# Causal attention: rows of the first quad loaded under the projection, ring buffers as tensors of their own, quads written out

### What does this kernel compute?

```python
def _L1_attn_ref(x, w_attn, b_attn, w_proj, b_proj):
    B, T, C, H = (4, 512, 256, 16)
    def pair_attention_mask(t):
        m = jnp.tril(jnp.ones((t, t), dtype=bool))
        odd = jnp.arange(1, t, 2)
        return m.at[odd, odd - 1].set(False)
    b, t, c = x.shape                      # here 4, 1024, 256
    hd = c // H                            # 16
    qkv = x @ w_attn.T + b_attn
    q, k, v = jnp.split(qkv, 3, axis=-1)
    ...
    scores = jnp.einsum('bhqd,bhkd->bhqk', q, k) * scale
    scores = jnp.where(pair_attention_mask(t), scores, -jnp.inf)
    w = jax.nn.softmax(scores, axis=-1)
    y = jnp.einsum('bhqk,bhkd->bhqd', w, v)
    y = y.transpose(0, 2, 1, 3).reshape(b, t, c)
    return y @ w_proj.T + b_proj
...
x = L0_attn_x
x = x + 0.5 * _L0_ffn_ref(_layernorm(x, axis=-1), ...)
x = x + _L0_attn_ref(_layernorm(x, axis=-1), ...)
x = x + 0.5 * _L0_ffn_ref(_layernorm(x, axis=-1), ...)
x = x + 0.5 * _L1_ffn_ref(_layernorm(x, axis=-1), ...)
x = x + _L1_attn_ref(_layernorm(x, axis=-1), ...)     # the part that the change touches
x = x + 0.5 * _L1_ffn_ref(_layernorm(x, axis=-1), ...)
return x
```

### What does the change do?

In the projection the DMA issues are written out group by group. Before the stores of group 3, the engine waits until the stores of groups 0 and 1 (batch 0) have landed; from then on it issues one of quad 0's 18 loads behind each pair of stores. For this `Qs`, `Ks`, `Qo` and `Ko` become three tensors each, of which the first is there during the projection; GpSimd fills its rows of ones at the projection's start, and the other two at the start of the quads. After the projection the loads of quad 1 alone are issued. On every engine the 16 quads are written out, with constants in place of registers; no loop is left there. TensorE's wait for the ones moves from the block's start to the first transposed scores of quads 0, 1 and 2.

```diff
                     add_picked(n)
 
 
-def project_qkv(ch, name, V, scratch):
+def project_qkv(ch, name, V, scratch, first_rows, ones_under):
 
 
 
...
             sem, ("proj", "biased", "part1", "part2", "part3", "v_turned", "v"))
         x_high, w_high, w_split = map(sem, ("x_high", "w_high", "w_split"))
         PASSES = ((0, 0), (0, 1), (1, 0))
+        FIRST_ROWS = 3
         written = [sem(f"written{m}") for m in range(NF)]
         with nc.Block() as block:
             def turns(eng, body):
...
 
             @block.sync
             def _(sp):
-                def step(g, b, u, end):
+                for g in range(GROUPS):
+                    b, u = g // 2, g % 2
+                    if g == FIRST_ROWS:
+                        for m in range(NF):
+                            sp.wait_ge(written[m], 32 * 2 + 32)
                     for m in range(4):
                         sp.wait_ge(p3_ok, g * 4 + m + 5)
                         for half in range(2):
                             quad = b * QUADS + 2 * (m % 2) + half
-                            dst = scratch[m // 2][bass.ds(quad, 1), :, :, u * GN:(u + 1) * GN]
+                            dst = scratch[m // 2][quad:quad + 1, :, :, u * GN:(u + 1) * GN]
                             sp.dma_start(dst.rearrange("q s p t -> p (q s) t"),
                                          part[half * QD:(half + 1) * QD, m, :, :]).then_inc(written[m], 16)
-                turns(sp, step)
+                        if g >= FIRST_ROWS:
+                            first_rows(sp, (g - FIRST_ROWS) * 4 + m)
                 for m in range(NF):
                     sp.wait_ge(written[m], 32 * GROUPS + 32)
 
...
                 nc.gpsimd.tensor_tensor(wa[:, 1, :, :], ch.waT[:, :, :], wa[:, 0, :, :], ALU.subtract
                                         ).then_inc(w_split, 1)
                 scale(1)
+                ones_under(0)
 
                 def step(g, b, u, end):
                     third_part(g, 0)
...
     VW = HD + 1
     AT_Y = 9
     NQ = 3
-    LOADS = 16 * 2 * (len(QPARTS) + 3)
+    ROWS_OF_QUAD = 2 * (len(QPARTS) + 3)
+    LOADS = 16 * ROWS_OF_QUAD
 
     def ring_places():
 
...
 
         V = ch.sb(name + "V", [P, QUADS, TPB, QD], ctx=ctx)
         scratch = [nc.dram_tensor(f"{name}parts{k}", (QUADS, 3, QD, SEQ), BF16).ap() for k in range(2)]
-        project_qkv(ch, name + "qkv_", V, scratch)
         until_y_done = ctx.enter_context(ExitStack())
+        Qs, Ks, Qo, Ko = [], [], [], []
+        sem = lambda s: ch.sem(name + s)
+        stacked = [sem(f"stacked{c}") for c in range(NQ)]
+        preset = sem("preset")
+
+        def ring_of_rows(c):
+            Qs.append(ch.sb(f"{name}Qs{c}", [STACK + 2, QUAD, SEQ], BF16, ctx=until_y_done))
+            Ks.append(ch.sb(f"{name}Ks{c}", [STACK + 2, QUAD, SEQ], BF16, ctx=until_y_done))
+            Qo.append(ch.sb(f"{name}Qo{c}", [SECOND + LEAD, 2, SEQ], BF16, ctx=until_y_done))
+            Ko.append(ch.sb(f"{name}Ko{c}", [SECOND + LEAD, 2, SEQ], BF16, ctx=until_y_done))
+
+        def stack_row(sp, q, c, i):
+
+            if i < 2 * len(QPARTS):
+                side, r = divmod(i, len(QPARTS))
+                rows = scratch[side][q:q + 1, (QPARTS, KPARTS)[side][r], :, :]
+                sp.dma_start((Qs, Ks)[side][c][r * HD:(r + 1) * HD, :, :],
+                             rows.rearrange("q (h p) t -> p (q h) t", p=HD)).then_inc(stacked[c], 16)
+                return
+            side, r = divmod(i - 2 * len(QPARTS), 3)
+            rows = scratch[side][q:q + 1, (QPARTS, KPARTS)[side][r], :, :]
+            odd = rows.rearrange("q (g o p) t -> p (q g) o t", o=2, p=HD)[:, :, 1, :]
+            sp.dma_start((Qo, Ko)[side][c][SECOND + r * HD:SECOND + (r + 1) * HD, :, :], odd).then_inc(stacked[c], 16)
+
+        def first_rows(sp, i):
+            if i < ROWS_OF_QUAD:
+                stack_row(sp, 0, 0, i)
+
+        def ones_under(c):
+            nc.gpsimd.drain()
+            nc.gpsimd.memset(Ks[c][STACK:STACK + 2, :, :], 1.0).then_inc(preset, 1)
+            nc.gpsimd.drain()
+
+        ring_of_rows(0)
+        project_qkv(ch, name + "qkv_", V, scratch, first_rows, ones_under)
+        for c in range(1, NQ):
+            ring_of_rows(c)
 
         Va = ch.sb(name + "Va", [P, NQ, TPB, (QUAD - 1) * VW + WIN], ctx=until_y_done)
-        Qs = ch.sb(name + "Qs", [STACK + 2, NQ, QUAD, SEQ], BF16, ctx=until_y_done)
-        Ks = ch.sb(name + "Ks", [STACK + 2, NQ, QUAD, SEQ], BF16, ctx=until_y_done)
-        Qo = ch.sb(name + "Qo", [SECOND + LEAD, NQ, 2, SEQ], BF16, ctx=until_y_done)
-        Ko = ch.sb(name + "Ko", [SECOND + LEAD, NQ, 2, SEQ], BF16, ctx=until_y_done)
         nm = ch.sb(name + "nm", [P, QUAD, QB], ctx=until_y_done)
         nm2 = ch.sb(name + "nm2", [P, QUAD, QB], ctx=until_y_done)
         mp = ch.sb(name + "mp", [P, 4, QUAD * QB], BF16, ctx=until_y_done)
...
         E = ch.sb(name + "E", [P, NPB, 2, 512], ctx=until_y_done)
         yT = ch.sb(name + "yT", [P, 512], ctx=until_y_done)
         rden = ch.sb(name + "rden", [P, 4, QUAD], ctx=until_y_done)
-        sem = lambda s: ch.sem(name + s)
-        stacked = [sem(f"stacked{c}") for c in range(NQ)]
         va_ok, filled, emptied, mp_ok, m_stored, shift_in = map(
             sem, ("va", "filled", "emptied", "mp", "m_stored", "shift_in"))
         s_ok, e_ok, pv_ok, y_ok, y_stored = map(sem, ("scores", "exp", "pv", "y", "y_stored"))
-        preset = sem("preset")
-
         def place(q, what, i=0):
 
             if q is None:
...
 
         def turns(eng, body):
 
-            with eng.Fori(0, QUADS // NQ) as t:
-                for c in range(NQ):
-                    body(t * NQ + c, t, c, False)
-            for c in range(QUADS % NQ):
-                body(QUADS // NQ * NQ + c, QUADS // NQ, c, True)
-        assert QUADS % NQ == 1
+            for q in range(QUADS):
+                body(q, q // NQ, q % NQ, q == QUADS - 1)
 
         with nc.Block() as block:
             @block.sync
             def _(sp):
                 def stack(q, c):
-                    for src, dst, parts in ((scratch[0], Qs, QPARTS), (scratch[1], Ks, KPARTS)):
-                        for r, k in enumerate(parts):
-                            rows = src[bass.ds(q, 1), k, :, :] if not isinstance(q, int) else src[q:q + 1, k, :, :]
-                            sp.dma_start(dst[r * HD:(r + 1) * HD, c, :, :],
-                                         rows.rearrange("q (h p) t -> p (q h) t", p=HD)).then_inc(stacked[c], 16)
-                    for src, dst, parts in ((scratch[0], Qo, QPARTS), (scratch[1], Ko, KPARTS)):
-                        for r in range(3):
-                            rows = src[bass.ds(q, 1), parts[r], :, :] if not isinstance(q, int) else \
-                                src[q:q + 1, parts[r], :, :]
-                            odd = rows.rearrange("q (g o p) t -> p (q g) o t", o=2, p=HD)[:, :, 1, :]
-                            sp.dma_start(dst[SECOND + r * HD:SECOND + (r + 1) * HD, c, :, :], odd
-                                         ).then_inc(stacked[c], 16)
+                    for i in range(ROWS_OF_QUAD):
+                        stack_row(sp, q, c, i)
 
                 def place_shift(q, c):
                     sp.wait_ge(m_stored, q + 1)
                     for r in range(2):
-                        sp.dma_start(Qs[STACK + r:STACK + r + 1, c, :, :].rearrange("o h (s t) -> o (h s) t", t=P),
+                        sp.dma_start(Qs[c][STACK + r:STACK + r + 1, :, :].rearrange("o h (s t) -> o (h s) t", t=P),
                                      mT[r * QUAD * QB:(r + 1) * QUAD * QB, :]).then_inc(shift_in, 16)
 
-                for c in range(2):
-                    stack(c, c)
+                stack(1, 1)
 
                 def step(q, t, c, end):
 
...
                         sp.sem_inc(ch.fence, 1)
                         stack(q + 2, (c + 2) % NQ)
 
-                with sp.Fori(0, QUADS // NQ - 1) as t:
-                    for c in range(NQ):
-                        step(t * NQ + c, t, c, False)
-                for c in range(NQ + 1):
-                    q = QUADS - NQ - 1 + c
-                    step(q, None, c % NQ, q + 2 >= QUADS)
+                for q in range(QUADS):
+                    step(q, q // NQ, q % NQ, q + 2 >= QUADS)
                 sp.wait_ge(shift_in, 32 * QUADS + 32)
 
             @block.gpsimd
             def _(pool):
                 nc.gpsimd.memset(Va[:, :, :, :], 1.0)
                 nc.gpsimd.drain()
-                nc.gpsimd.memset(Ks[STACK:STACK + 2, :, :, :], 1.0).then_inc(preset, 1)
-                nc.gpsimd.drain()
+                for c in range(1, NQ):
+                    ones_under(c)
 
                 def step(q, t, c, end):
 
...
                     act.wait_ge(y_ok, q * 2 + Q + 2)
                     if Q or end:
                         act.wait_ge(filled, place(q, "last y0" if end else "y0")[0] + (1 if Q else 0))
-                    elif not isinstance(q, int):
```

(16 more changed lines are left out.)

### Where does the old version spend its time?

How to read it: one execution, slowest core, us unless ns; L and a number is a source line. 1 busy time by engine, 2 the same in 40 slices (tenths; PEclk the granted TensorE clock), 3 DMA queues, 4 the chain that set the end, 5 groups by cost and what they waited for, 6 DMA issues and landing times. The chain is left out here.

```text
span 2563.6 us, 42162 instructions
## 1 busy us (share of the span) xinstructions
PE 2058.2 (80%) x11491; PEld 1356.1 (53%) x11492; DVE 1844.1 (72%) x3714; ACT 895.0 (35%) x1746; POOL 890.0 (35%) x889
## 2 busy tenths in 40 slices
PE   2599997689998658888776698998989865788885
PEld 1366666556665646677555233333333454567764
DVE  5698874498886776668976676776767377666696
ACT  1222224322222323333255255554555422233331
POOL 1344432144443656665245000000000035666641
PEclk9799997899999569999989699988989885899997
DMA  4000001100001512223336443334242024122234
GB/s 161 1 1 0 0 0 26 25 1 1 0 0 42 171 58 80 80 78 108 106 81 145 69 63 45 54 57 62 37 57 31 1 79 153 58 81 79 81 119 141
DMA packets 110245, 155.69 MB, mean 61 GB/s; under 512 B 20758, under 2 KB 77372, under 8 KB 109628
## 3 DMA queue, kind: packets, MB, share of 16 engines
q1 hardware_dynamic: 90416, 104.43, 18.1%
q0 software_dynamic: 17472, 48.80, 5.9%
q10 hardware_dynamic: 2252, 1.29, 0.2%
HBM read 107.00 MB, written 47.20 MB: 60 GB/s over the span
## 5 line engine op out<-in xcount | busy, mean ns | idle before, releaser
L1882 DVE TENSOR_REDUCE t_nm<-ps 128x1 f32<-128x512 f32 (+3 forms) x768 | 391.1, 552 | 152.9 <-PE ps L1972 75.4
L1948 ACT ACTIVATE t_E<-ps 128x1024 f32<-128x1024 f32 (+3 forms) x384 | 295.6, 808 | 280.1 <-PE ps L1998 225.9
L1377 PE MATMUL ps<-m_w,m_xT 128*128 (+1 forms) x1248 | 348.4, 415 | 0.0
L1377 PEld LDWEIGHTS ps<-m_w,m_xT 128*128 128x128 f32 x1248 | 223.5, 190 | 54.7 <-issue 4.4
L535 PE MATMUL ps<-wgT,f_xT 128*128 128x352 f32 x512 | 188.2, 517 | 37.0 <-DVE f_h L437 35.0
L496 POOL TENSOR_TENSOR f_h<-f_h,f_hmagic 128x704 f32<-128x704 f32 x64 | 108.0, 1688 | 298.4 <-DVE f_h L182 298.4
L1995 PE MATMUL ps<-t_Qs,t_Ks 98*128 98x512 bf16 (+3 forms) x768 | 208.0, 352 | 4.4 <-DMA t_Qs<-t_mT 3.4
L1867 POOL COPY t_Va<-t_V 128x128 f32 (+1 forms) x64 | 16.1, 295 | 542.2 <-DVE t_mp L1893 541.7
L1397 PE MATMUL ps<-m_w,m_hT 128*128 (+1 forms) x1248 | 202.0, 298 | 0.7 <-DVE m_hT L1476 0.7
L569 PE MATMUL ps<-wdT,f_hT 128*128 128x256 f32 (+1 forms) x768 | 191.1, 391 | 7.4 <-DVE X L472 5.4
L1967 PE MATMUL ps<-t_Ks,t_Qs 48*128 48x512 bf16 (+3 forms) x384 | 137.9, 359 | 70.4 <-DVE t_nm L1882 47.0
(11 more groups left out here) (285 smaller groups left out, 4078.0 us busy)
## 6 DMA issues: line engine op xcount, KB each, us to landing
m_yl<-m_picked_out SPq DMA_DIRECT2D x64, 256.0 KB, 2.8
m_raw<-in_L_ffn_rw SPq DMA_DIRECT2D x48, 256.0 KB, 3.3
t_parts<-t_qkv_part SPq DMA_DIRECT2D x64, 192.0 KB, 2.8
t_Qs<-t_parts SPq DMA_DIRECT2D x96, 128.0 KB, 4.2
t_Ks<-t_parts SPq DMA_DIRECT2D x96, 128.0 KB, 6.9
m_rows<-m_xn SPq DMA_DIRECT2D x16, 512.0 KB, 4.1
m_xg<-m_rows POOLq DMA_DIRECT2D x64, 128.0 KB, 3.1
X<-in_L_attn_x SPq DMA_DIRECT2D x4, 1024.0 KB, 14.2
```

Of the source, the lines that this page charges most:

```text
L1377: last = nc.tensor.matmul(ps[:, H1 + u, :], xT[:, u, kx, k, :], of_expert(w1, kw, e, k), start=n == 0, stop=n == 3 * DC - 1)
L1882: nc.vector.tensor_reduce(dst, ps[:, bank, 0:n], AX_X, ALU.max, negate=True).then_inc(emptied, 1)
L1948: nc.scalar.activation(E[:, s % NPB, :, 0:n], ps[:, bank:bank + 2, 0:n], ACT.Exp, scale=float(HD) ** -0.5).then_inc(e_ok, 1)
```

### How long did it take before?

| what | before |
|---|---|
| median of 3 runs | 2563.77 us (2554.85 to 2571.64) |
| the profiled execution: time, span | 2565.47 us, 2563.6 us |
| granted TensorE clock, mean share of full speed | 0.89 |
| PE busy over the span | 2058.2 us (80%) |
| DVE busy over the span | 1844.1 us (72%) |
| projection's groups | from 1301.1 us to 1395.1 us |
| first score matmul of the prologue | 1414.45 us |
| maxima of quad 0 ready, quads begin | 1447.1 us |
| last quad's values divided | 2033.3 us |

### What happened to the run time?

Run time went down by 1.8%.

| | before | changed |
|---|---|---|
| median, us | 2560.64 (2554.85 to 2571.64, 4 runs) | 2516.34 (2510.74 to 2518.76, 4 runs) |
| ratio to the kernel before | | 0.9824, 95% interval 0.9801 to 0.9848 |
| span of the profiled execution, us | 2563.6 | 2513.0 |
| granted clock, mean | 0.89 | 0.908 |
| instructions | 42162 | 39639 |

The change makes the kernel about 44 us, or 1.8%, faster. The two traces can be laid beside each other by four marks: the split of the weights at the projection's start, the head of the quads' block, the first quad's maxima ready, and the last quad's values divided.

The account below looks back on a forecast made before the run. The prediction took quad 0's maxima to run on a chain between TensorE and VectorE, untouched by loads. From 2563.8 us it took 15 (entry), 28 (jumps) and 2 (loop ends), added 4 (projection): about 2522 us, range 2498 to 2546.

Parts of the forecast that it names:

- The entry: Quad 0's prologue: with its rows already in place when the block opens, the maxima start about 15 us earlier.
- The jumps: Quads beginning a new pass of the loop: written out, their longer periods go, saving 28 us of 32.4 read.
- Entering and leaving the loop: At the start and end of the quads' loop: writing the quads out saves 2 us more.
- The added cost in the projection: In the projection: 18 early loads share queues with the stores, for which ScalarE already waits at times; adds 4 us.
- The counter-case: Sixteen written-out quads: each pauses some 7 us for code fetch, about 2630 us; slower by over 1% given 0.05.
- The sum: Whole kernel: 2563.8 less 15, 28 and 2, plus 4, gives 2522.8, about 2522 us.

### Why the time came out as it did, and where the prediction was right and wrong

**The main cause of the gain is that VectorE no longer jumps back between the quads.** In the loop of five passes each of the four jumps was followed by a pause of VectorE of 3.5 to 3.6 us, put down to issue. TensorE has a ring of three PSUM banks ahead of VectorE's reductions, so it stood still as well, 4.4 us, and its matmuls then ran at a low clock: 0.50, with TensorE busy all the time, in the 5.6 us behind the second jump's pause. At the other three jumps VectorE paused once more five reductions later, for 2.9 to 3.1 us. The quads with a jump had periods of 41.04, 40.12, 43.75 and 43.14 us where straight ones had 33.90, together 32.4 us more. If 2.7 us in each of the last two are a low clock of the kind that lengthened straight quads by as much, the jumps themselves cost about 27 us; that is an estimate. Looping every engine again, with the rest of the change kept, took the quads from 549.39 back to 585.76 us, against 586.07 us before the change. Looping VectorE alone did the same, 588.85 us. Looping all the other engines and not VectorE brought back none of these pauses; the quads then took 561.70 us, the excess over 549.39 us lying in 0.23 us more for each quad and in stretches at a low clock.

Point by point:

- The prediction was 2522 us, with 2498 to 2546 as its range; 2516.34 us was measured. It forecast a gain of about 41 us (1.6%); the two medians differ by 44.3 us.
- The entry: the prediction expected the prologue to start 15 us earlier, since the first loads had been issued only at the head of the quads' block. That step was right. The prologue shrank by 14.7 us, from 48.23 to 33.53 us. With the loads alone put back to the block's head it took 49.67 us.
- The jumps: it took 28 us for the four quads that began a new pass, of 32.4 us read from their periods. This was right in size. Its account, one pause of 3.53 us and slower matmuls behind it, fits the second jump: one pause of 3.57 us, then matmuls at a clock of 0.50 for which VectorE waited 2.05 us, and 6.2 us lost in the quad. It is incomplete for the other three, where VectorE paused a second time, 3.02 us in the first of them, which lost 7.1 us. By the difference of these two quads, an estimate, the second pause adds about 0.9 us, since it lies where the low clock would have held VectorE up anyway.
- Entering and leaving the loop: it took 2 us. No pause of VectorE's issue shows at either place. In their stead stands a term that it left out: within a pass a quad took 33.90 us and written out 33.57 us, and over fifteen periods this makes 5.0 us. In the loop VectorE's divisions show 45 waits of under 0.2 us for issue, 7.5 us in all, and written out none. With VectorE alone looped, straight quads took 33.67 us; with the others looped, 33.80 us.
- The added cost in the projection: it took 4 us for loads that share the queues with the stores. The size was right (3.65 us), the cause wrong. The step that failed is that GpSimd's fill of ones would cost nothing in its idle time. The fill ran beside VectorE's normalisation of four tiles, which took 4.73 us in place of 1.38 us, and TensorE waited for them. With the fill alone moved to the quads' block the projection took 109.89 us, against 109.82 us before the change, and the kernel 2507.57 us. With the 18 loads issued late and the fill left in place the projection took 112.92 us, 0.5 us less than in the changed kernel and 1.6 us less than in the slowest of the others; with the loads early and the fill moved it was as long as before the change, so the loads cost little, 1.6 us by the widest of these comparisons.
- The counter-case, that straight code would pause in every quad because it has to be fetched, did not come: nine of fourteen periods stand at 33.56 to 33.63 us, and in the other five VectorE has no such pause either.
- The sum: by the traces the entry gave 14.7 us, the jumps 32.4, the straight quads 5.0; the projection took back 3.65 and stretches at a low clock 0.7. That makes 47.7 us, where 41 were forecast and the medians show 44.3. That the forecast came so near is in part luck, since the wrong cause in the projection had the right size and the 2 us for entering and leaving stood for a term of 5.0 us with another cause.

What a jump waits for can be read from the DMA packets, since two of the core's queues, q8 and q14, carry instructions and no data. The first two lines are the packets of q14 (count, MB, share) in the two pauses behind the first jump of the kernel before, 1555.61 to 1559.15 and 1562.54 to 1565.56 us. The third is from the second jump, the stretch from 1670.50 to 1671.42 us, before VectorE's fifth reduction had ended.

```profile
q14 instruction: 1, 0.01, 1.2%
...
q14 instruction: 1, 0.01, 1.9%
...
q14 instruction: 1, 0.01, 5.3%
```

Each of VectorE's long pauses (2.9 to 4.0 us) in this trace, and in those with all engines or VectorE alone looped again, holds one such packet, of about 8 KB. At the second jump the second packet came earlier, and no second pause shows. That VectorE waits for these packets is read from this coincidence alone. In the changed kernel q14 carries 17 packets over the quads and VectorE never waits for issue: there the code comes ahead of its use. Over the whole kernel VectorE's loop goes with 15 more packets of q14, 68 against 53 with the other engines looped and 73 against 58 with them written out.

The other queue goes with TensorE. It carried 37 packets in the kernels whose TensorE loops over three quads, and 61 where its quads are written out. In the kernel before none came between 1560 and 1980 us, in which TensorE jumped back three times without a pause for issue. With a loop over six quads 28 came in that stretch (the first line), one of them in the 3.38 us for which TensorE paused at its jump, between 1651.08 and 1654.46 us (the second line):

```profile
q8 instruction: 28, 0.46, 0.5%
...
q8 instruction: 1, 0.02, 2.0%
```

The Trainium skill, on its page "Runtime: NRT & Kernel Launch", section "Instruction fetch mechanics", says that instructions are fetched ahead in straight order, and that a taken branch to a target outside the part held makes the engine wait for a fetch by DMA. The trace agrees with both halves: no pause of VectorE in straight code, one of 3.0 to 4.0 us with a packet of instructions in it at each of its jumps. The same section gives TensorE room for 2048 instructions, more than the others have. In this kernel the 4160 matmuls of sixteen quads and as many weight loads make 1560 instructions for three quads and 3120 for six, register work left out. That is an estimate from the trace's counts; TensorE's loop over three quads drew no packets and showed no pause, the one over six did both, which fits the page. Where between the two sizes the limit lies is not shown here; nor is it shown why VectorE's second packet comes late enough for a second pause at most jumps.

For the fill, the Trainium skill's page "SBUF — State Buffer", section "Who interferes with whom", says that GpSimd and VectorE's scalar operations in their two-port modes share a pair of ports which one of them holds for a whole instruction. The trace agrees in length: beside a fill of 3.51 us the first of VectorE's four operations took 3.77 us in place of 0.41, and the group 3.35 us more. That these operations ran in a two-port mode is not shown.

What stays open: some quads without a jump run with a low clock in their first half, most of them 2.5 to 4.8 us longer for it, in all of these kernels, and no pause of an engine explains it. They make the sixteen quads vary (546.41, 549.39 and 553.38 us with the same written-out code), and no experiment here was aimed at them.

### What carries over to other kernels?

Look at the period of a loop's passes and not at its mean: if the first steps behind the jump are longer and an engine's idle time there is put down to issue, the jump costs what writing out the passes would give back, here 6.2 to 7.1 us for each jump that can be read by itself, and it is enough that one engine with little buffer ahead of it does the jumping. Packets of the instruction queues inside the pause point to a fetch of code. Loads that a stage needs at once can go under the stage before it as soon as their source is complete, at almost no cost to a stage that is not short of DMA. An idle GpSimd is not free room for a fill: put it where VectorE is not on the critical path, as here behind the projection.

### What did the runs show of the hardware that was not expected?

- A jump back cost VectorE two pauses, 3.53 and 3.02 us in the first such quad, each with one packet of an instruction queue in it. TensorE had none with a body of three quads, and its instruction queue was silent; with a body of six, TensorE paused for 3.38 us.
- A pause of one engine can cost more through the clock of another: behind 3.57 us of VectorE, TensorE worked 5.6 us at a granted clock of 0.50, and the quad lost 6.2 us in all.
- A fill by GpSimd of two partitions with 4096 bf16 elements each, 3.51 us, stretched a group of four 128x256 operations of VectorE from 1.38 to 4.73 us, all of it in the first of the four.
- Written-out code, with constants in place of registers in the waits and addresses, was worth 0.33 us in a quad of 33.9 us, though the engines' busy time in it stayed the same (TensorE 31.63 against 31.64 us, VectorE 26.36 against 26.38).
